# Time-mix and mixture-of-experts kernel: the second time mix in other tiles, VectorE's loop written out, a new order table

## The chip, the cores and the metric

The kernel runs on one core of one Trainium2 chip. The metric is the time of one execution on the device in microseconds (us), taken as the median of several runs. TensorE does the matrix work, VectorE and ScalarE the elementwise work, GpSimd (POOL) a few tiny operations, and SyncE (SP) issues every DMA. Each engine has its own instruction stream; they meet in semaphores only.

## The reference

Input x has 4 sequences of 2048 tokens with 256 channels, all float32. The two halves, each wrapped in a layer norm and a residual:

```python
x = x + _layernorm(_L0_attn_ref(_layernorm(x), ...))
x = x + _layernorm(_L0_ffn_ref(_layernorm(x), ...))

def _L0_attn_ref(x, ...):
    x = x + lif(time_mix(layer_norm(x, ln1_s, ln1_b), ...))
    x = x + lif(channel_mix(layer_norm(x, ln2_s, ln2_b), ...))

def time_mix(x, ...):                     # xx is x shifted by one token
    k, v = (x*tmk + xx*(1-tmk)) @ Wk, (x*tmv + xx*(1-tmv)) @ Wv
    sr = sigmoid((x*tmr + xx*(1-tmr)) @ Wr)
    return sr * wkv(w_decay, u, k, v) @ Wo            # a scan over the tokens

def channel_mix(x, ...):
    k = square(relu((x*tmk + xx*(1-tmk)) @ Wk))       # 256 -> 1024
    return sigmoid((x*tmr + xx*(1-tmr)) @ Wr) * (k @ Wv)

def _L0_ffn_ref(x, ...):                  # 8 heads of 32 channels, 16 experts, best 2 of 16
    t = (x @ Wm + bm).reshape(-1, 32)
    w = softmax(t @ expert_emb); topw, topi = top_k(w, 2)
    eo = gelu(t @ W1[e] + b1[e]) @ W2[e] + b2[e]      # for every expert e
    return (sum of topw * eo over the chosen two).reshape(...) @ Wo + bo
```

`lif` is a leaky integrate-and-fire scan whose output is 1 where a membrane value reaches 1. The kernel computes the membrane without resets, takes its maximum, and only if that reaches the threshold runs a slow redo (`slowly1`, `slowly2`) behind a branch.

## The kernel before

The 2048 tokens are cut into 16 chunks of 128 tokens of all 4 sequences. A chunk passes through four parts: `mix` (first norms, time mix and its scan, the mixing for the second half), `channel` (channel mix, second spiking, the projection into the experts' space, the routing), `experts` (64 turns over 16 experts and 4 pairs of heads, in 16 units of 4) and `tail` (output projection, last norm). The parts of different chunks run beside each other: copy n of the loop holds `mix(n)`, `channel(n-1)`, `experts(n-2)` and `tail(n-3)`. Three passes fill this pipeline (`FIRST`, `FILL1`, `FILL2`), thirteen copies of the loop follow (`MERGED`), then two passes drain it (`DRAIN1`, `DRAIN2`) and one last `tail`.

Nothing schedules this at run time. Every part is a Python generator that yields a label before each step, and `run` walks through a table of labels and lets whichever part stands at that label emit its step. Each engine walks through the same table and emits only its own steps, so a table is the order of every engine at once. On before, each engine's loop over n is a hardware loop (`Fori`) whose body is `MERGED` once.

The labels that matter here. On TensorE: `l0` to `l63` are the first layers of the expert turns into hp (two buffers, L1140), `y0`, `y0_` to `y15_` the second layers of a unit, in two halves, into rp (L1160), `q0`/`q1` the sums of eight units (L1125), `out` the output projection (L1175), `r2`/`r2_` and `f0` to `f3_` the channel mix's first projections, `kv` to `kv3` its second, `t1`, `k`, `v`, `r`, `u` those of the time mix, `t4`, `pj`, `lg`, `wT` those of the routing, `ft`/`ft2` a transpose of the maxima. Projections share one PSUM tile, mp, of two banks. On ScalarE: `e0` to `e63` are the Gelu of a turn, hp to g (L578); `rr`, `g0` to `g3`, `yt`, `th`, `wc` read mp; `ex`, `re`, `ex2` are Exp, Tanh and Exp of the scan; `ra` is the routing's Exp; `cb0`/`cb1` copy rp. On VectorE: `c0` to `c15` weight a unit's result, rp to cw (L983), `z` is the output's bias (L990) and the statistics behind it, `fz` the last norm (L1000), `o dl pq nm y` the scan, `gt li2 ap3 ap4 fl2` the second spiking, `fl` the first one's branch, `d2`/`mx2` the second time mix (L868, L877), `lg rb rc rd` the routing. On SyncE: `w0` to `w15` load a unit's routing weights (4 DMAs each), `sp0` and `sp1` spread the projected tokens into ts (16 DMAs each), `ws` stores the routing weights, `xl`, `xf`, `xb` load tokens.

What holds a step back around the change: turn l(i) needs the Gelu of turn i-2 (hp has two buffers). `y`u needs `c`u-1 (rp is one tile) and `y0` needs `z`, which reads rp too. `mx2` writes c2 and c3, which before it hold t_hi and the routing weights, so it waits for the DMAs of `sp0`, `sp1` and `ws`:

```python
if not first:
    dve.wait_ge(s["ts0_in"], n * HALF_TS)
    dve.wait_ge(s["ts1_in"], n * HALF_TS)
    dve.wait_ge(s["wd_out"], n * 16)
```

Of the kernel before, what the change touches and what calls it, by code (L numbers as in the profile page):

```python
# [38 lines left out]
MERGED = """l0 w0 e0 w1 l1 e1 q1 l2 l3 cb1 out z r2 e2 xl l4 e3 e4 l5 e5 r2_ rr l6 y0 e6 f0 l7 e7 f0_ y0_ l8 g0 f1 l9 e8 c0  # L39
st0 l10 e9 w2 f1_ s0 e10 l11 g1 y1 e11 sm0 y1_ l12 l13 c1 e12 ap0 f2 l14 e13 f2_ l15 w3 y2 s1 y2_ c2 e14 l16 g2  # L40
s2 e15 l17 e16 t1 at y3 d1 mxk y3_ ct l18 e17 f3 l19 e18 e19 f3_ l20 c3 e20 w4 xb l21 y4 y4_ g3 l22 e21 e22 k w5
l23 mxv k_ c4 e23 l24 ke l25 y5 mxr e24 o y5_ n5 w6 e25 dl l26 kv c5 w7 e26 l27 l28 e27 kv1 e28 l29 kv2 e29 l30
s3 l31 e30 fz kv3 gt y6 li2 y6_ xf l32 c6 e31 v e32 l33 l34 v_ ap3 ap4 e33 y7 e34 y7_ ve ex r st r_ c7 re l35
ex2 pq l36 e35 q0 w8 w9 ft2 cb0 l37 fl2 y8 y8_ e36 l38 e37 c8 l39 e38 e39 t4 l40 y9 y9_ nm c9 l41 yt e40 l42 pj
e41 e42 l43 w10 e43 l44 e44 w11 l45 y10 e45 l46 xs e46 l47 y10_ l48 y e47 l49 c10 e48 e49 l50 e50 l51 e51 pj_
l52 w12 th l53 y11 y11_ tl0 e52 e53 tl1 c11 lg l54 e54 l55 y12 w13 y12_ l56 ra rb e55 c12 u e56 l57 y13 l58 rc
e57 sm1 l59 e58 sp0 e59 y13_ l60 w14 e60 l61 l62 c13 e61 y14 e62 w15 y14_ rd wT l63 wc ws u_ e63 c14 sp1 y15 li
y15_ c15 ft fl d2 mx2""".split()
# [2 lines left out]
FILL1 = """xl st0 r2 r2_ rr sm0 f0 f0_ g0 ap0 f1 f1_ g1 s0 s1 f2 f2_ g2 t1 at ct d1 s2 f3 f3_ g3 s3 kv kv1 kv2 mxk mxv mxr
kv3 gt li2 xf k k_ ap3 ke ap4 v v_ ve ft2 o dl ex r fl2 r_ re t4 yt pj pj_ sm1 pq xs ex2 nm th tl0 tl1 lg ra sp0
rb rc y u rd wT wc ws sp1 u_ li ft fl d2 mx2""".split()
FILL2 = """w0 l0 e0 l1 l2 e1 e2 l3 e3 l4 l5 w1 e4 y0 l6 e5 l7 r2 e6 xl r2_ l8 rr e7 y0_ f0 l9 e8 f0_ e9 g0 l10 f1 l11 c0
e10 st0 l12 e11 f1_ g1 l13 y1 y1_ e12 f2 c1 s0 sm0 l14 e13 f2_ l15 y2 ap0 e14 y2_ g2 e15 w2 t1 at l16 ct s1 c2
d1 y3 l17 e16 f3 l18 w3 mxk f3_ e17 w4 e18 y3_ mxv s2 g3 l19 l20 k e19 l21 c3 e20 l22 k_ e21 ke l23 e22 e23 y4
y4_ c4 kv l24 l25 e24 kv1 e25 w5 kv2 s3 kv3 mxr l26 e26 y5 w6 gt y5_ l27 c5 l28 e27 v e28 l29 e29 y6 o l30 l31
e30 v_ xf e31 y6_ l32 ve dl c6 li2 y7 ap3 r w7 e32 l33 l34 ex e33 y7_ e34 r_ re c7 l35 l36 q0 e35 ft2 ex2 cb0 w8
y8 e36 l37 y8_ l38 e37 l39 pq e38 e39 l40 nm l41 c8 y9 ap4 e40 fl2 e41 y9_ l42 w9 xs e42 l43 t4 yt e43 l44 pj
l45 e44 e45 pj_ l46 c9 y th l47 e46 y10 w10 tl0 y10_ e47 c10 l48 e48 w11 l49 l50 e49 tl1 l51 e50 e51 lg l52 w12  # L60
ra y11 y11_ l53 u e52 c11 rb y12 e53 y12_ l54 l55 e54 w13 e55 sp0 c12 l56 w14 l57 e56 l58 y13 e57 l59 e58 rc l60
y13_ e59 l61 e60 e61 rd c13 l62 wT wc l63 sm1 w15 y14 ws y14_ c14 sp1 e62 u_ e63 y15 li y15_ c15 ft fl d2 mx2""".split()
DRAIN1 = """w0 l0 l1 q1 e0 xb e1 l2 cb1 l3 out r2 w1 z e2 e3 l4 l5 e4 e5 r2_ rr l6 y0 f0 l7 e6 e7 f0_ g0 y0_ f1 l8 l9 f1_ e8
c0 e9 y1 l10 g1 e10 f2 f2_ g2 l11 w2 n5 l12 y1_ f3 e11 e12 c1 l13 f3_ e13 g3 l14 s0 e14 l15 e15 y2 y2_ l16 c2
e16 y3 w3 y3_ l17 e17 l18 w4 kv s1 e18 c3 l19 l20 kv1 e19 e20 l21 y4 s2 fz e21 y4_ l22 c4 s3 l23 e22 w5 kv2 l24
e23 l25 kv3 e24 l26 e25 e26 y5 l27 l28 st e27 y5_ e28 l29 gt e29 c5 l30 e30 l31 y6 w6 y6_ e31 xf l32 l33 w7 e32
c6 e33 y7 l34 l35 e34 y7_ c7 l36 e35 e36 li2 l37 w8 ap3 q0 e37 l38 l39 ap4 w9 ft2 cb0 y8 y8_ e38 e39 c8 l40 l41
w10 e40 e41 y9 l42 l43 y9_ fl2 e42 e43 l44 c9 w11 t4 e44 l45 yt l46 y10 e45 e46 y10_ l47 e47 l48 pj c10 pj_ l49
y11 e48 th l50 e49 xs tl0 y11_ tl1 w12 sp0 l51 e50 c11 l52 e51 e52 lg l53 w13 l54 e53 l55 y12 ra e54 y12_ l56
e55 rb e56 c12 y13 l57 l58 e57 rc y13_ l59 c13 w14 w15 e58 l60 e59 y14 l61 e60 l62 y14_ e61 l63 rd e62 wT e63  # L70
c14 y15 y15_ wc c15 ws sp1""".split()
DRAIN2 = """l0 w0 e0 l1 q1 w1 e1 cb1 l2 e2 l3 out e3 l4 l5 z e4 e5 y0 l6 e6 l7 e7 y0_ c0 l8 l9 e8 y1 e9 w2 l10 l11 e10 e11
y1_ l12 c1 e12 l13 y2 l14 e13 e14 l15 w3 y2_ l16 e15 e16 c2 l17 e17 y3 l18 l19 xb y3_ e18 e19 l20 l21 c3 e20 w4
e21 n5 y4 l22 l23 e22 y4_ e23 l24 e24 w5 c4 l25 y5 e25 l26 e26 l27 y5_ e27 c5 l28 w6 l29 e28 w7 y6 l30 e29 e30
fz l31 y6_ l32 e31 c6 l33 y7 y7_ e32 l34 st e33 e34 l35 c7 e35 q0 l36 cb0 l37 y8 w8 e36 e37 l38 e38 l39 y8_ c8
w9 e39 l40 l41 y9 e40 e41 l42 l43 e42 y9_ l44 c9 e43 l45 e44 e45 y10 l46 l47 e46 y10_ e47 w10 l48 l49 c10 y11
e48 e49 w11 l50 l51 y11_ e50 e51 l52 e52 c11 l53 y12 w12 l54 e53 w13 l55 y12_ e54 e55 l56 c12 l57 e56 y13 l58
e57 l59 e58 y13_ l60 e59 c13 l61 e60 y14 e61 w14 l62 e62 l63 e63 y14_ c14 y15 y15_ w15 c15""".split()
# [1141 lines left out]
```

## Time and profile before

| what | value |
|---|---|
| time, median of 3 runs | 2317.15 us (2316.94 to 2319.96) |
| profiled execution: time | 2326.23 us |
| profiled execution: span | 2324.4 us, mean granted clock of TensorE 0.979 |
| TensorE busy | 2121.8 us, 91% |
| VectorE busy | 1447.0 us, 62% |
| ScalarE busy | 1483.1 us, 64% |
| GpSimd busy | 138.8 us, 6% |
| one copy of the loop (from `l0` to the next `l0`) | 135.8 us |
| before the first copy, behind the last | 326.3 us, 232.3 us |

The busy shares are means over the whole run; a copy of the loop has stretches with different limits, and they are read from the stretch. A matmul's end is modelled in this profile, so TensorE's idle time is a lower bound; the step from one start to the next is exact. "Issue" is idle time in which an engine waited for nothing that the profile shows.

### The profile page before, as it was taken

How to read it: one execution, taken by the hardware profiler on the slowest of the kernel's cores; microseconds unless marked ns; L12 is line 12 of the kernel's file. 1: busy time of each engine (PE TensorE's matmuls, PEld its weight loads, DVE VectorE, ACT ScalarE, POOL GpSimd, SP SyncE). 2: the span in 40 equal slices, each digit the busy share in tenths (PEclk: the TensorE clock that was granted, in tenths of full speed). 3: DMA queues.
4: the chain of work that ended last, by engine and by line, in shares of the span. 5: the costliest groups of instructions: out<-in, count | busy, mean ns of one | idle time of the engine just before them, and what ended most of it. 6: DMA issues, size and time to landing. Idle time of an engine off the chain costs nothing. (4 is left out here: it accounts for less than half of the span.)

```text
span 2324.4 us, 32128 instructions
## 1 busy us (share of the span) xinstructions
PE 2121.8 (91%) x9824; PEld 935.4 (40%) x9824; DVE 1447.0 (62%) x1956; ACT 1483.1 (64%) x1520; POOL 138.8 (6%) x333
## 2 busy tenths in 40 slices
...
GB/s 102 9 36 84 71 110 84 110 92 91 111 84 122 81 111 93 87 111 87 122 81 110 94 83 112 90 123 79 110 96 82 113 88 125 77 111 88 118 132 82
DMA packets 119720, 220.44 MB, mean 95 GB/s; under 512 B 34496, under 2 KB 64064, under 8 KB 119616
## 3 DMA queue, kind: packets, MB, share of 16 engines
...
q8 instruction: 20, 0.33, 0.1%
...
## 5 line engine op out<-in xcount | busy, mean ns | idle before, releaser
L578 ACT ACTIVATE g<-hp,b1t 128x1024 f32<-128x1024 f32 x1024 | 1093.2, 1113 | 550.1 <-PE hp L1140 528.1
L1140 PE MATMUL hp<-ts,w1s 128*128 128x512 f32 x2048 | 745.9, 469 | 52.7 <-ACT g L578 47.8
L983 DVE SCALAR_TENSOR_TENSOR cw<-rp,b2t,wbs 128x1024 f32<-128x1024 f32 x256 | 328.4, 1283 | 394.9 <-PE rp L1160 314.1
L1140 PEld LDWEIGHTS hp<-ts,w1s 128*128 128x128 f32 x2048 | 349.5, 189 | 498.4 <-ACT g L578 269.7
L1160 PE MATMUL rp<-g,w 128*32 128x512 f32 x4096 | 508.9, 602 | 24.4 <-DVE comb L990 11.9
L1049 PE MATMUL mp<-c,fwk 128*128 128x512 f32 x512 | 245.2, 603 | 9.2 <-ACT AT L502 4.9
L1089 PE MATMUL mp<-c,fwv 128*128 128x512 f32 x512 | 229.4, 592 | 1.3 <-ACT c L551 1.3
L1160 PEld LDWEIGHTS rp<-g,w 128*32 128x32 f32 x4096 | 101.3, 109 | 279.7 <-issue 241.8
L1089 PEld LDWEIGHTS mp<-c,fwv 128*128 128x128 f32 x512 | 96.8, 189 | 102.1 <-issue 97.2
L1049 PEld LDWEIGHTS mp<-c,fwk 128*128 128x128 f32 x512 | 94.4, 190 | 105.8 <-issue 80.3
L1125 PE MATMUL rp<-cw,stack 128*32 128x512 f32 x1024 | 118.2, 602 | 3.3 <-DVE cw L983 2.8
L1049 PE MATMUL mp<-s,wo 128*128 128x512 f32 x128 | 67.7, 656 | 46.1 <-DVE last_y L846 42.7
L837 DVE RECIPROCAL s<-s 128x1024 f32<-128x1024 f32 x16 | 104.7, 6544 | 0.1
L890 DVE COPY c<-last_v 128x8 f32<-128x8 f32 x16 | 2.8, 175 | 159.8 <-PE mp L1089 159.8
L551 ACT ACTIVATE c<-mp 128x1024 f32<-128x1024 f32 x64 | 65.4, 1022 | 42.1 <-PE mp L1049 41.8
L885 DVE TENSOR_TENSOR c<-c 128x1024 f32<-128x1024 f32 x64 | 78.0, 1219 | 16.3 <-ACT c L551 13.0
L877 DVE SCALAR_TENSOR_TENSOR c<-c,vecs,AT 128x512 f32<-128x512 f32 x64 | 43.8, 746 | 61.0 <-DMA ts<-c 60.9
L1049 PE MATMUL mp<-c,fwr 128*128 128x512 f32 x128 | 64.0, 627 | 12.7 <-DVE c L877 12.7
L1049 PE MATMUL mp<-s,wk 128*128 128x512 f32 x128 | 62.9, 618 | 5.2 <-DVE s L801 3.6
L801 DVE SCALAR_TENSOR_TENSOR s<-s,vecs,AT 128x512 f32<-128x512 f32 x96 | 67.2, 745 | 0.5
L1049 PE MATMUL mp<-s,wv 128*128 128x512 f32 x128 | 59.9, 593 | 2.4 <-ACT s L518 2.4
L1049 PE MATMUL mp<-c,wm 128*128 128x512 f32 x128 | 59.9, 593 | 1.8 <-ACT c L554 1.8
...
## 6 DMA issues: line engine op xcount, KB each, us to landing
wbs<-wd SPq DMA_DIRECT2D x1024, 128.0 KB, 2.6
ts<-c SPq DMA_DIRECT2D x512, 64.0 KB, 2.0
...
```

The costliest lines, as they stand in the source:

```text
L551: sc.activation(kk[r], mp[:, :, :], ACT.Relu).then_inc(s["relu"], 1)
L578: sc.activation(g[:, i % GS], hp[i % 2][:, :, :], ACT.Gelu, bias=b1t[:, e:e + 1]).then_inc(s["g_ok"], 1)
L801: q.did(ve.scalar_tensor_tensor(blk(dst, k), blk(D, k), vec(m, k), before(blk(AT, k)), ALU.mult, ALU.add))
L837: q.did(ve.reciprocal(DEN, DEN))
L877: q.did(ve.scalar_tensor_tensor(blk(dst, k), blk(D2, k), vec(tm, k), before(blk(AT2, k)), ALU.mult, ALU.add))
L885: ve.tensor_tensor(kk[r], kk[r], kk[r], ALU.mult).then_inc(s["sq"], 1)
L983: ve.scalar_tensor_tensor(cw[:, u % CW], rp[:, :, :], b2t[:, gg:gg + 1], wbs[:, i], ALU.add, ALU.mult).then_inc(s["c_ok"], 1)
L1049: t = te.matmul(mp[:, m, :], w[:, k, c:c + P], rhs[:, k, :], start=k == 0, stop=k == nk - 1)
L1089: t = te.matmul(mp[:, h, :], fwv[:, k, h * P:(h + 1) * P], kk[r][:, k % 2, :], start=k == 0, stop=k == FB - 1)
L1125: t = te.matmul(rp[HD * r:HD * r + HD, c, :], stack[:, :], cw[:, (r // 2) * NG + gg, r % 2, :], start=gg == 0, stop=gg == NG - 1)
L1140: t = te.matmul(hp[i % 2][:, h, :], w1s[:, e, :], ts[:, 2 * q + h, :], start=True, stop=True)
L1160: t = te.matmul(rp[HD * j:HD * j + HD, i, :], w2[:, EG * gg + j, :], g[:, (EG * u + j) % GS, i, :], start=True, stop=True)
```

## The change

Three things are changed. First, the tiles of the second time mix: its difference D2 and its two outputs XR2 and XK2 lie in s3, s4 and s7, tiles of the time mix's own chain whose contents are used up by then, in place of c1, c2 and c3. With that its waits for the channel part's transposes and DMAs go, and other steps get waits on what now lies in these tiles: `re`, `rr`, `g0`, `ap0` and `gt`. Second, VectorE's loop over n is a Python loop: its instructions stand thirteen times one after the other, redo code included (1771 instructions before, 6707 now, a copy of 411); the other engines keep their hardware loop. Third, all tables but `FIRST` hold a new order.

```diff
-MERGED = """l0 w0 e0 w1 l1 e1 q1 l2 l3 cb1 out z r2 e2 xl l4 e3 e4 l5 e5 r2_ rr l6 y0 e6 f0 l7 e7 f0_ y0_ l8 g0 f1 l9 e8 c0
...
+MERGED = """l0 e0 l1 e1 w0 q1 l2 cb1 l3 e2 r2 r2_ e3 l4 e4 l5 xl out e5 rr w1 z l6 l7 n5 e6 f0 st0 f0_ g0 e7 l8 xb y0 y0_ fz
...
-        D2, XR2, XK2, TH2 = seg(c1), seg(c2f), seg(c3f), seg(c1)
+        D2, XR2, XK2, TH2 = seg(s3), seg(s4), seg(s7), seg(c1)
...                                              # ScalarE: re
+                if not first:
+                    act.wait_ge(s["fk_ps"], n * 4)
                 q.did(sc.activation(TH, mseg, ACT.Tanh, scale=0.5))
...                                              # ScalarE: rr, g0 to g3
-                act.wait_ge(s["mix2"], m * MIX2 + 4)
+                if not first:
+                    act.wait_ge(s["wt_ps"], m)
...
-                    if r == 2 and not first:
+                    if r == 0 and not first:
                         act.wait_ge(s["ts0_in"], m * HALF_TS)
                         act.wait_ge(s["ts1_in"], m * HALF_TS)
...                                              # VectorE: ap0
+                if not first:
+                    dve.wait_ge(s["r2_ps"], n)
...                                              # VectorE: d2, mx2
-                if not first:
-                    dve.wait_ge(s["wt_ps"], n)
...
-                if not first:
-                    dve.wait_ge(s["ts0_in"], n * HALF_TS)
-                    dve.wait_ge(s["ts1_in"], n * HALF_TS)
-                    dve.wait_ge(s["wd_out"], n * 16)
...                                              # VectorE: gt
+                if not first:
+                    dve.wait_ge(s["wd_out"], m * 16)
...
-            with dve.Fori(3, NCH) as n:
+            for n in range(3, NCH):
                 run(MERGED, mix(n), channel(n - 1), experts(n - 2), tail(n - 3))
...                                              # TensorE: r2, f0 to f3
-                yield from project(fwr, halves(c2f), "r2_ps", "r2", "r2_", m)
+                yield from project(fwr, halves(s4), "r2_ps", "r2", "r2_", m)
...
-                    yield from project(fwk, halves(c3f), "fk_ps", f"f{r}", f"f{r}_", m, 2 * r)
+                    yield from project(fwk, halves(s7), "fk_ps", f"f{r}", f"f{r}_", m, 2 * r)
```

What the new order does at three places. Tiles are named without their numbers (s for s1 to s7, c for c1 to c6).

TensorE, head of the loop, behind `q1`; before:

```order
L1140 MATMUL hp<-ts,w1s 128x512 x2
...
L1175 MATMUL rp<-fo,comb 128x256 x8
...
L1049 MATMUL mp<-c,fwr 128x512 x2
...
L1140 MATMUL hp<-ts,w1s 128x512 x2
...
L1049 MATMUL mp<-c,fwr 128x512 x2
...
L1140 MATMUL hp<-ts,w1s 128x512 x2
L1160 MATMUL rp<-g,w 32x512 x4
```

The same place now:

```order
L1141 MATMUL hp<-ts,w1s 128x512 x2
...
L1050 MATMUL mp<-s,fwr 128x512 x2
...
L1050 MATMUL mp<-s,fwr 128x512 x2
...
L1176 MATMUL rp<-fo,comb 128x256 x8
...
L1050 MATMUL mp<-s,fwk 128x512 x4
...
L1161 MATMUL rp<-g,w 32x512 x8
```

Both halves of `r2` have moved ahead of `out`, and `y0 y0_` behind both halves of `f0`.

VectorE, from the first spiking's last step to `z`, with the loop's end between them; before:

```order
L859 SCALAR_TENSOR_TENSOR last_v<-s 128x8
L868 TENSOR_TENSOR c<-AT 128x1024
L872 REGISTER_ALU
L877 SCALAR_TENSOR_TENSOR c<-c,vecs,AT 128x512 x4
L1008 REGISTER_ALU
L1008 COMPARE_AND_BRANCH
L990 TENSOR_TENSOR comb<-rp,bo_b 128x1024
```

The same place now:

```order
L864 SCALAR_TENSOR_TENSOR last_v<-s 128x8
L871 TENSOR_TENSOR s<-AT 128x1024
L876 SCALAR_TENSOR_TENSOR s<-s,vecs,AT 128x512 x4
L991 TENSOR_TENSOR comb<-rp,bo_b 128x1024
L657 BN_STATS stats_f<-comb 128x6 x4
```

The loop's count and its branch are gone, and the mix writes s tiles.

ScalarE, from `ve` (the copy of v out of mp) to the Gelu behind `ex2`; before:

```order
L521 COPY s<-mp 128x1024
L524 ISA
L525 ACT_TABLE_LOAD
L525 ACTIVATE A<-s 128x8x128
L526 ACTIVATE s<-s 128x1024
L529 ACTIVATE s<-mp 128x1024
L533 ACTIVATE s<-s,uw 128x512 x2
...
L578 ACT_TABLE_LOAD
L578 ACTIVATE g<-hp,b1t 128x1024
```

The same place now:

```order
L525 ACT_TABLE_LOAD
L525 ACTIVATE A<-s 128x8x128
L526 ACTIVATE s<-s 128x1024
...
L581 ACT_TABLE_LOAD
L581 ACTIVATE g<-hp,b1t 128x1024
...
L588 COPY comb<-rp 128x512
...
L531 ACTIVATE s<-mp 128x1024
L535 ACT_TABLE_LOAD
L535 ACTIVATE s<-s,uw 128x512 x2
...
L581 ACT_TABLE_LOAD
```

Four turns' Gelu and `cb0` stand between the Exp of `ex` and the Tanh of `re`, with two table loads more.

## Rows read from the trace of the kernel before

**Rows 1.** Stretches: us; busy of TensorE, its loads, VectorE, ScalarE, GpSimd; clock; DMA.

```profile
185.50:326.30 140.80, 130.45 (x568) 54.48 (x567) 85.38 (x110) 94.89 (x96) 5.47 (x16) 0.96 0.31 89
...
1141.60:1277.40 135.80, 130.30 (x615) 58.12 (x614) 89.65 (x122) 92.73 (x95) 7.83 (x18) 1.00 0.35 99
```

**Rows 2.** The same columns: one copy of the loop cut in two at `gt`.

```profile
1141.60:1214.40 72.80, 71.09 (x301) 33.72 (x304) 35.26 (x61) 43.70 (x45) 5.21 (x9) 1.00 0.30 84
1214.40:1277.40 63.00, 59.21 (x318) 24.40 (x310) 54.39 (x61) 49.03 (x50) 2.62 (x9) 1.00 0.40 116
```

**Rows 3.** Waits of the whole run: us in total, times, longest.

```profile
DVE c L877 <- DMA ts<-c: 60.9, 15, 5.1
...
DVE comb L990 <- issue: 41.7, 12, 3.8
...
DVE tick L649 <- issue: 35.0, 32, 3.3
...
PE mp L1049 <- DVE c L877: 12.7, 15, 5.1
PE rp L1160 <- DVE comb L990: 11.9, 13, 1.3
```

**Rows 4.** Timeline, VectorE, one seam: start, us, instruction, idle before it and releaser.

```profile
1277.35 1.28 DVE L983 SCALAR_TENSOR_TENSOR cw<-rp,b2t,wbs 128x1024 f32<-128x1024 f32 x1 [0.66 <-PE rp L1160]
...
1280.51 1.23 DVE L868 TENSOR_TENSOR c<-AT 128x1024 f32<-128x1024 f32 x1
1285.75 2.74 DVE L877 SCALAR_TENSOR_TENSOR c<-c,vecs,AT 128x512 f32<-128x512 f32 x4 [4.01 <-DMA ts<-c]
1292.33 1.22 DVE L990 TENSOR_TENSOR comb<-rp,bo_b 128x1024 f32<-128x1024 f32 x1 [3.84 <-issue]
```

**Rows 5.** Timeline, TensorE, the same seam.

```profile
1283.29 3.62 PE L1175 MATMUL rp<-fo,comb 128*128 128x256 f32 x16
1287.29 1.98 PE L1049 MATMUL mp<-c,fwr 128*128 128x512 f32 x4 [0.39 <-DVE c L877]
...
1291.35 1.03 PE L1140 MATMUL hp<-ts,w1s 128*128 128x512 f32 x2
1293.70 1.06 PE L1160 MATMUL rp<-g,w 128*32 128x512 f32 x8 [1.32 <-DVE comb L990]
```

**Rows 6.** Timeline, TensorE, second part of the copy before that seam.

```profile
1216.66 1.88 PE L1049 MATMUL mp<-s,wv 128*128 128x512 f32 x4
...
1243.62 0.73 PE L1140 MATMUL hp<-ts,w1s 128*128 128x512 f32 x2 [0.74 <-ACT g L578]
1244.28 1.07 PE L1160 MATMUL rp<-g,w 128*32 128x512 f32 x8
```

**Rows 7.** Timeline, SyncE's DMA issues, end of that copy.

```profile
1259.27 10.04 SPq L323 DMA_DIRECT2D ts<-c  x16
1269.57 3.92 SPq L349 DMA_DIRECT2D wbs<-wd  x8
...
1274.23 10.03 SPq L323 DMA_DIRECT2D ts<-c  x16
```

**Rows 8.** Timeline, VectorE, behind the jump over the redo code in the fill.

```profile
189.69 0.15 DVE L649 COPY tick<-tick 128x1 f32<-128x1 f32 x1 [3.26 <-issue]
```

**Rows 9.** Timeline, ScalarE, at the scan's Exp.

```profile
1222.24 1.28 ACT L525 ACT_TABLE_LOAD   x1
1223.54 1.06 ACT L525 ACTIVATE A<-s 128x1024 f32<-128x1024 f32 x1
```

**Rows 10.** Timeline, VectorE, four of the units' weightings (`c7`, `c8`, `c11`, `c14`).

```profile
1223.10 1.28 DVE L983 SCALAR_TENSOR_TENSOR cw<-rp,b2t,wbs 128x1024 f32<-128x1024 f32 x1
...
1234.52 1.28 DVE L983 SCALAR_TENSOR_TENSOR cw<-rp,b2t,wbs 128x1024 f32<-128x1024 f32 x1 [0.62 <-PE rp L1160]
...
1255.82 1.28 DVE L983 SCALAR_TENSOR_TENSOR cw<-rp,b2t,wbs 128x1024 f32<-128x1024 f32 x1 [0.33 <-PE rp L1160]
...
1273.82 1.28 DVE L983 SCALAR_TENSOR_TENSOR cw<-rp,b2t,wbs 128x1024 f32<-128x1024 f32 x1 [2.44 <-DMA wbs<-wd]
```

More of the change, by code:

```diff
@@ L43 @@
[L43 to L47, printed above, removed]
@@ L48 @@
-y15_ c15 ft fl d2 mx2""".split()
+MERGED = """l0 e0 l1 e1 w0 q1 l2 cb1 l3 e2 r2 r2_ e3 l4 e4 l5 xl out e5 rr w1 z l6 l7 n5 e6 f0 st0 f0_ g0 e7 l8 xb y0 y0_ fz
+sm0 e8 f1 l9 s0 c0 e9 ap0 l10 f1_ l11 y1 y1_ g1 e10 f2 e11 c1 l12 l13 f2_ e12 e13 l14 g2 w2 l15 e14 y2 e15 w3
+y2_ t1 at st c2 d1 l16 mxk l17 ct y3 y3_ f3 e16 e17 l18 l19 c3 e18 f3_ e19 s1 g3 l20 w4 l21 y4 w5 mxv y4_ k s2
+e20 l22 e21 l23 k_ e22 mxr e23 l24 c4 l25 ke e24 y5 y5_ e25 kv w6 l26 l27 e26 kv1 l28 e27 l29 kv2 e28 s3 e29 l30
+l31 kv3 e30 o c5 l32 dl y6 e31 y6_ gt v e32 l33 l34 w7 c6 e33 v_ e34 l35 li2 xf ap3 ve l36 ap4 y7 e35 ex y7_ r
@@ L49 @@
+ft2 l37 c7 w8 q0 e36 l38 fl2 e37 l39 r_ cb0 pq e38 y8 e39 y8_ re w9 ex2 l40 e40 c8 y9 y9_ nm l41 c9 l42 e41 e42
+l43 e43 w10 l44 l45 e44 y10 e45 l46 y10_ l47 e46 l48 e47 t4 y c10 l49 e48 sm1 yt w11 l50 xs e49 pj e50 l51 pj_
+l52 e51 th l53 tl0 y11 y11_ e52 e53 tl1 c11 lg l54 y12 y12_ l55 e54 l56 ra e55 w12 u rb u_ e56 l57 e57 l58 c12
+y13 rc l59 e58 y13_ l60 e59 w13 l61 c13 e60 y14 e61 l62 l63 e62 sp0 w14 rd li y14_ c14 e63 wT y15 wc w15 y15_
+c15 ft ws fl d2 mx2 sp1""".split()
 FIRST = """xl st0 sm0 ap0 t1 at ct d1 mxk mxv mxr pb0 k k_ ke v v_ ve o dl pb1 ex r r_ re ex2 pq nm y pb2 u u_ li ft sm1 fl
@@ L50 @@
 d2 mx2""".split()
[L51 to L75, printed above, removed]
@@ L76 @@
-w9 e39 l40 l41 y9 e40 e41 l42 l43 e42 y9_ l44 c9 e43 l45 e44 e45 y10 l46 l47 e46 y10_ e47 w10 l48 l49 c10 y11
-e48 e49 w11 l50 l51 y11_ e50 e51 l52 e52 c11 l53 y12 w12 l54 e53 w13 l55 y12_ e54 e55 l56 c12 l57 e56 y13 l58
-e57 l59 e58 y13_ l60 e59 c13 l61 e60 y14 e61 w14 l62 e62 l63 e63 y14_ c14 y15 y15_ w15 c15""".split()
+FILL1 = """r2 xl r2_ st0 sm0 rr f0 f0_ g0 ap0 t1 at ct d1 f1 f1_ g1 f2 f2_ s0 g2 f3 f3_ s1 g3 s2 mxk k k_ ke s3 mxv mxr o
+dl kv kv1 kv2 kv3 gt v xf li2 v_ ap3 ve r ap4 ft2 fl2 ex r_ pq re ex2 t4 yt pj nm xs pj_ th sm1 tl0 tl1 y lg ra
```

29 lines of the change are left out of this document (26 added, 3 removed).

## The prediction

> **What bounds the kernel now.** I read the stretches first. The run is a fill, thirteen equal copies of the loop of some 135.8 us, and two drain passes; one copy has TensorE busy for 130.3 of 135.8 us at a granted clock of 1.00, which is the 2.4 GHz level, so what a change can win in the thirteen copies is a few us each and not a tenth of the run [rows 1]. Cut at `gt`, the two parts of a copy differ. In the first 72.8 us TensorE is busy for 71.1 and VectorE for 35.3: TensorE alone is the bound. In the last 63.0 us TensorE has 59.2 and VectorE 54.4, and VectorE's chain (`gt`, `li2`, `c7`, `pq`, `c8`, `nm`, `y`, `tl`, routing, `c13`) runs nearly without a hole: two engines are close to the bound together [rows 2]. A saving on VectorE in the first part is therefore worth nothing unless TensorE was waiting for just that instruction, and a delay on VectorE in the second part is worth nearly its full length.
>
> Then the waits. TensorE waits for `z` (the tile comb, L990) in all thirteen copies, 11.9 us in sum, and for the second time mix (L877) 12.7 us in 15 places, 5.1 of them once in the fill. Behind these two stand VectorE's own waits: 60.9 us in 15 places for the ts DMAs before L877, and 41.7 us in 12 places of "issue" before `z` [rows 3]. The seam of a copy shows the chain: `c15` ends at 1278.63, `fl` and `d2` at 1281.74, then 4.01 us for the ts DMAs, the mix until 1288.49, then 3.84 us in which VectorE waits for nothing that the profile shows, and `z` only at 1292.33 [rows 4]. TensorE has `out` at 1283.29, `r2` at 1287.29 after 0.39 us idle, and the half unit `y0` only at 1293.70 [rows 5].
>
> **The change, part by part.**
>
> *Seam, TensorE.* From `l6` to `y0` 2.35 us pass (1291.35 to 1293.70); where nothing is waited for, the same step takes 0.66 (1243.62 to 1244.28) [rows 5, 6]. That is 1.69 us, and with the 0.39 before `r2` 2.08. The sum of the waits gives less (11.9/13 = 0.92 and (12.7-5.1)/14 = 0.54) [rows 3], since a matmul's end is modelled; I take 2.0. In the new order `r2` and `r2_` stand before `out`, and `y0` behind `f0_ l8`. Without the DMA wait the mix starts at 1281.8; the half that `r2` reads takes half of 2.74 us, so it is there at 1283.2, while TensorE comes to `r2` at 1283.29, when `out` started before [rows 4, 5]. That is even; I charge 0.2. `out` then ends some 4.6 us later (two halves of `r2` at 1.7 and two l at 0.5), `z` takes 1.22, and `y0` is due some 5 us behind the end of `out`, so `z` is covered by 3.6 us. Result: -1.8 per copy, 13 x 1.8 = -23.4 us. Bounds per copy: 0 (something else is late there) and -2.1.
>
> *The waits that move.* The DMA wait goes from the mix to the Relu `g0` on ScalarE, behind which `e7` queues. The spread that it waits for is issued from 1274.23 on in the copy shown; the DMA wait of the mix ended at 1285.75 [rows 4, 7]. `g0` is due about 18 us after the seam at 1277.4, so near 1296: covered by 10 us, and 0. If that cover were gone, `e7` and then `l9` would be late by what is missing. `ap0` waits for `r2_`, which ends some 14 us before it is due; `rr`, `re` and `gt` wait for things done a copy earlier: 0.
>
> *VectorE in 13 copies.* The 41.7 us of "issue" before `z` belong to the jump back to the loop's head; straight code has none [rows 3]. All of it lies in the first part of a copy, where VectorE is idle half the time [rows 2], and its only price to TensorE, the wait on `z`, is counted above. So 0 more. Register work of the loop goes too, which no row separates: between 0 and a few tenths of a us per copy, and I take 0.
>
> The two jumps over the redo code stay in each copy. They cost 1.02 us each ((35.0-3.3)/31) in the loop and about that in five of the six places outside it, but 3.26 us once in straight code, at the end of the fill [rows 3, 8]. I take 1.02. *The Trainium skill, "Runtime: NRT & Kernel Launch", section "Instruction fetch mechanics", says that prefetch runs straight on and that a taken branch to a target outside the present window must wait for a fetch, and that full unrolling is therefore preferred. The row before `z` agrees with its first half; but every copy holds two such branches of its own, and by this rule the 3.26 us could be met in any copy.* That is a rival below.
>
> *ScalarE's order.* Before, `ex re ex2` stood together, between two table loads of 1.28 us; now `e36 e37 cb0 e38 e39` stand between `ex` and `re`, so that the table is changed twice more: 2 x 1.28 = 2.57 us of ScalarE per copy, 33.4 us in all [rows 9]. Covered, it costs 0; fully exposed, 33.4. *The Trainium skill, "ScalarE: Activation LUTs", section "What ACT_TABLE_LOAD costs", adds a drain of 1.38 us to each load. The trace does not show it: the load begins at 1222.24 and the next activation at 1223.54 [rows 9]. With it the upper end would be 69 us.*
>
> *The second part.* VectorE's order has `c6` before `li2` and `fl2` before `pq`. Before, `c7` started at 1223.10, 6.4 us after `v` at 1216.66 [rows 6, 10]; now `li2` waits for `c6`, which waits for the end of `y6_`, and `l35 l36` stand before `y7`, so I get `c7` 7.8 us after `v`. `c7` to `c8` took 11.4 us (1223.10 to 1234.52) [rows 10]; now, without waits for the Exp between, 10.9. `c8` so comes 0.85 us later. From `c8` to `c11` VectorE's order is the same as before: `nm c9 y c10 tl0 tl1 c11`, 21.3 us. From the end of `c11` to the seam the chain runs over SyncE: `w13`, sixteen ts DMAs of 10.04 us, `w14`, its landing, `c14`: from 1257.10 to 1273.82, 16.7 us [rows 7, 10]. Then `c14` 1.28, `y15 y15_` 1.9, `ft` 0.2: 20.1, where before 20.3 passed until 1277.4. TensorE has its own debts there: `y9` now has only `l40` before it and waits some 1.3 us for `c8`, and `l41` to `l45` stand in a row, where each l after the second waits for an activation; against that `l48` to `l51`, four in a row before, are broken up by `t4`. I take +0.6 per copy (0.85 less 0.2), 13 x 0.6 = +7.8 us. Bounds: +2.57 (the table loads exposed) and -1.4 (see the second rival).
>
> *The rest of the first part* keeps the runs of l as they were (two between halves of a projection): 0, give or take 0.5 per copy. *Fill and drain*: the same seam comes twice more, 2 x 0.54 = -1.1; the orders differ otherwise, and the fill's last pass has 10 us of TensorE idle [rows 1]: bounds -10 and +8.
>
> Sum: -23.4 + 7.8 - 1.1 = -16.7 us. The profiled execution took 2326.23 us (span 2324.4), 9 us above the median of the runs, 2317.15; the difference is taken off the median: 2300.
>
> **Rivals.**
>
> *The second part shortens too.* In the copy shown the row at 1243.62 has TensorE idle for 0.74 us behind an activation [rows 6]; the second part has 63.0 - 59.2 = 3.8 us of such holes [rows 2]. If the new places of `t4`, `pj`, `u` and the l take 1.4 us of them instead of costing 0.6: 13 x 2.0 = 26 less, 2274. For it: `u_` no longer waits for `wc`. Against: VectorE's and SyncE's chains above allow little.
>
> *The table loads are exposed.* Place: `e36` to `e43`, where about 14 us of ScalarE (five activations, `cb0`, `re`, `ex2`, four loads) stand against 11 us of TensorE. If the hp buffers are never refilled before `q0`, `e40` sets `l42` and then `y10`, `c10`, and all of 2.57 counts instead of 0.6: 13 x 2.0 = +26, 2326, slower. From 1.8 us per copy on it takes the whole gain of the seam. Against: `q0` and `r_` are 5 us of TensorE without an l.
>
> *The jumps miss.* If `fl` costs 3.26 in all copies, the second mix is 2.24 us late, `r2` with it: 13 x 2.24 = +29, 2329, slower. For it, one case in six of straight code [rows 3, 8]; against, five in six.
>
> *Nothing moves.* The wait on `z` is gone, and `r2`, now early, waits for the mix instead, since `c15` is late by `c14`'s DMA wait of 2.44 us [rows 10], which has only `wT` before `y15` to hide behind. With 1.3 us of this in each copy the gain is gone: 2317.
>
> **How the numbers follow.** Forecast 0.46, own range 2288 to 2312; second part shorter 0.22; table loads 0.12; jumps 0.07; nothing 0.13. A change of less than 0.2% (4.6 us) can't be told from none here. Faster: 0.46 + 0.22 = 0.68; same: 0.13 and the edge of the first, 0.14; slower: 0.18. The range 2268 to 2325 takes in the second rival and most of the first slow one.
>
> **What would show it.** Right: no "issue" before `z`, no DMA wait before the second mix, `r2` within 0.3 us of the second of two l, six table loads in a copy instead of four, copies of 134.6 us, 13 loads more to Exp. Wrong: copies of 135.8 with a wait of `y9`, `y10` or `y15` for cw that is longer than 2 us; `tick` after a jump at 3 us; TensorE behind activations for over 3 us between `q0` and `y10`; or a wait of `g0` for ts.

## The result and the profile after

The changed kernel takes 2294.99 us (median of 4 runs, 2291.39 to 2299.29); the kernel before, run beside it, 2318.56 (2316.94 to 2320.86). The ratio is 0.9897, 95% interval 0.9877 to 0.9917: 1.0% faster. The forecast was 2300, range 2268 to 2325. The profiled executions are 2326.23 us before and 2291.39 after, the fastest of its four.

The stretches run from one start of `l0` on TensorE to the next, in us of the profiled executions; "mean of a copy" is the thirteen copies over 13:

| | to first `l0` | second fill pass | 13 copies | mean of a copy | first drain pass | rest | span |
|---|---|---|---|---|---|---|---|
| before | 185.5 | 140.8 | 1765.8 | 135.8 | 126.1 | 106.2 | 2324.4 |
| after | 176.2 | 135.6 | 1753.7 | 134.9 | 117.9 | 106.2 | 2289.6 |

So of 34.8 us between these two executions the copies give 12.1, and fill and drain 22.7. The forecast had it the other way: 15.6 and 1.1. The medians of the runs lie only 23.6 us apart: the profiled execution of before took 7.7 us more than its kernel's median, that of after 3.6 less. The thirteen copies of after are not alike: eight take 133.9 to 134.2, the others 135.4 to 137.3.

The stretches of after that answer to [rows 1, 2], with the same columns: the second fill pass, one copy, that copy cut at `gt`, the first drain pass.

```profile
176.20:311.80 135.60, 126.36 (x569) 55.88 (x567) 84.98 (x107) 96.10 (x98) 11.13 (x16) 0.96 0.34 96
1256.20:1390.40 134.20, 129.08 (x617) 58.24 (x616) 89.81 (x121) 95.25 (x97) 13.54 (x18) 1.00 0.34 100
1256.20:1328.20 72.00, 71.69 (x312) 34.51 (x315) 36.70 (x63) 43.37 (x45) 5.35 (x9) 1.00 0.33 93
1328.20:1390.40 62.20, 57.39 (x309) 23.73 (x301) 53.12 (x59) 51.88 (x52) 8.19 (x9) 1.00 0.36 107
2065.50:2183.40 117.90, 113.71 (x576) 51.85 (x575) 54.22 (x79) 80.89 (x80) 1.20 (x2) 1.00 0.39 110
```

In the first part TensorE now has 0.3 us of holes where it had 1.7. The second part still has 4.8 of 62.2. The drain pass has 4.2 us of holes; before, the same pass had 8.6:

```profile
2092.10:2218.20 126.10, 117.50 (x578) 51.20 (x574) 54.29 (x79) 81.19 (x80) 1.21 (x2) 0.99 0.34 101
```

The waits of after, in the columns of [rows 3]:

```profile
DVE comb L991 <- PE rp L1176: 113.2, 16, 10.2
...
PE rp L1161 <- DVE cw L984: 46.2, 46, 3.4
...
PE mp L1050 <- DVE s L876: 10.0, 3, 5.1
...
PE rp L1161 <- DVE comb L991: 0.5, 1, 0.5
```

The three waits that the change aims at are gone: no ts DMA before the mix, no "issue" before `z` (it now waits for `out`), and TensorE's waits for `z` are down from 11.9 us to 0.5. One wait has grown: TensorE waits 46.2 us for cw, where before it waited 4.9:

```profile
PE rp L1160 <- DVE cw L983: 4.9, 8, 1.5
```

The seam on VectorE, which answers to [rows 4]: the mix starts right behind `d2`.

```profile
1256.27 1.28 DVE L984 SCALAR_TENSOR_TENSOR cw<-rp,b2t,wbs 128x1024 f32<-128x1024 f32 x1 [2.05 <-PE rp L1161]
...
1259.43 1.23 DVE L871 TENSOR_TENSOR s<-AT 128x1024 f32<-128x1024 f32 x1
1260.69 2.74 DVE L876 SCALAR_TENSOR_TENSOR s<-s,vecs,AT 128x512 f32<-128x512 f32 x4
1270.43 1.22 DVE L991 TENSOR_TENSOR comb<-rp,bo_b 128x1024 f32<-128x1024 f32 x1 [6.99 <-PE rp L1176]
```

And on TensorE, [rows 5]: `r2`, two l, `out`, then (left out here) two l and `f0`, then `l8` and `y0`, without one idle time between them.

```profile
1262.25 3.70 PE L1050 MATMUL mp<-s,fwr 128*128 128x512 f32 x8
1265.38 1.49 PE L1141 MATMUL hp<-ts,w1s 128*128 128x512 f32 x4
1266.70 3.62 PE L1176 MATMUL rp<-fo,comb 128*128 128x256 f32 x16
...
1274.11 1.04 PE L1141 MATMUL hp<-ts,w1s 128*128 128x512 f32 x2
1275.08 1.93 PE L1161 MATMUL rp<-g,w 128*32 128x512 f32 x16
```

The second part of that copy on TensorE, [rows 6]: `l40`, `y9`, then `l41` to `l45`, and at the end `y15`.

```profile
1347.07 0.74 PE L1141 MATMUL hp<-ts,w1s 128*128 128x512 f32 x2
1348.66 1.92 PE L1161 MATMUL rp<-g,w 128*32 128x512 f32 x16 [0.84 <-DVE cw L984]
1350.52 0.72 PE L1141 MATMUL hp<-ts,w1s 128*128 128x512 f32 x2
1351.63 0.72 PE L1141 MATMUL hp<-ts,w1s 128*128 128x512 f32 x2 [0.39 <-ACT g L581]
...
1388.51 1.92 PE L1161 MATMUL rp<-g,w 128*32 128x512 f32 x16 [1.83 <-DVE cw L984]
```

From `l40` to `y9` 1.59 us pass, where 0.66 do without a wait, and the l behind it stand 1.0 apart. These are the debts that the prediction named. `y15` waits because `c14` is late, and `c14` because its weights are: SyncE issues `w14` (with `w15`) behind the 10 us of `sp0`, [rows 7, 10].

```profile
1366.88 5.26 SPq L349 DMA_DIRECT2D wbs<-wd  x8
1372.33 10.04 SPq L323 DMA_DIRECT2D ts<-c  x16
1382.63 3.93 SPq L349 DMA_DIRECT2D wbs<-wd  x8
```

```profile
1387.17 1.28 DVE L984 SCALAR_TENSOR_TENSOR cw<-rp,b2t,wbs 128x1024 f32<-128x1024 f32 x1 [1.27 <-DMA wbs<-wd]
```

**The copies that are longer.** Two of them, the ninth and the tenth, have a late jump each: behind the jump over the redo code VectorE stands for longer than the usual 1.0 us. Its timeline:

```profile
1395.87 0.15 DVE L652 COPY tick<-tick 128x1 f32<-128x1 f32 x1 [3.47 <-issue]
...
1613.75 0.69 DVE L826 TENSOR_SCALAR A<-A 128x1024 f32<-128x1024 f32 x1 [2.64 <-issue]
```

The first delays the mix, and TensorE waits 2.35 us before `r2`; the second lies behind the jump, and `y9` comes 2.6 us later than in the eighth copy. In three others (the first, second and fourth) the granted clock falls after TensorE's idle time before `y15`. TensorE's timeline there, and the stretches before, in and behind the fall (granted clock: third number from the right):

```profile
581.58 2.98 PE L1161 MATMUL rp<-g,w 128*32 128x512 f32 x16 [1.80 <-DVE cw L984]
```

```profile
578.50:581.50 3.00, 1.22 (x12) 0.42 (x4) 1.76 (x3) 1.84 (x3) 0.00 (x0) 1.00 0.81 234
582.40:585.60 3.20, 3.20 (x16) 1.15 (x9) 1.00 (x1) 0.00 (x0) 0.00 (x0) 0.50 0.45 104
585.80:589.00 3.20, 3.20 (x30) 0.95 (x33) 2.09 (x7) 2.07 (x2) 0.00 (x0) 1.00 0.43 104
```

For 3.4 us the clock is at 1.2 GHz instead of 2.4, and `y15` with its second half takes 2.98 us instead of 1.92. The idle time before `y15` is 2.14, 1.80 and 2.08 us in these three copies. In the other ten it is 1.50 to 1.83 us, and the clock stays as it is. The first copy has a second fall of 3.4 us at its head.

### The profile page after: what moved, and what is told of

Same layout as the page of the kernel before. It is cut to its first block and busy times, and to the rows that moved or that the text cites. A ratio compares the mean times of both kernels' runs of the same rounds, so it can differ in the third digit from the quotient of the medians.

```text
span 2289.6 us, 31300 instructions
## 1 busy us (share of the span) xinstructions
PE 2099.3 (92%) x9824; PEld 938.9 (41%) x9824; DVE 1448.3 (63%) x1956; ACT 1515.1 (66%) x1546; POOL 213.2 (9%) x333
## 5 line engine op out<-in xcount | busy, mean ns | idle before, releaser
L1141 PE MATMUL hp<-ts,w1s 128*128 128x512 f32 x2048 | 738.5, 471 | 26.4 <-ACT g L581 22.9
L1161 PE MATMUL rp<-g,w 128*32 128x512 f32 x4096 | 509.0, 604 | 47.1 <-DVE cw L984 46.2
L1141 PEld LDWEIGHTS hp<-ts,w1s 128*128 128x128 f32 x2048 | 358.7, 190 | 403.1 <-issue 190.8
L1050 PE MATMUL mp<-s,fwk 128*128 128x512 f32 x512 | 244.1, 605 | 5.9 <-ACT AT L502 2.4
L1050 PEld LDWEIGHTS mp<-s,fwk 128*128 128x128 f32 x512 | 93.7, 191 | 121.3 <-issue 98.1
L1126 PE MATMUL rp<-cw,stack 128*32 128x512 f32 x1024 | 117.9, 602 | 5.2 <-DVE cw L984 5.2
L450 POOL TENSOR_TENSOR tiny_c<-rs,one 128x4 f32<-128x4 f32 x16 | 10.1, 634 | 891.9 <-DVE last_v L913 891.9
L1050 PE MATMUL mp<-s,wo 128*128 128x512 f32 x128 | 62.2, 630 | 33.0 <-DVE last_y L851 22.2
L991 DVE TENSOR_TENSOR comb<-rp,bo_b 128x1024 f32<-128x1024 f32 x16 | 19.6, 1225 | 113.2 <-PE rp L1176 113.2
L884 DVE TENSOR_TENSOR c<-c 128x1024 f32<-128x1024 f32 x64 | 78.0, 1220 | 11.5 <-ACT c L554 10.9
L1050 PE MATMUL mp<-s,fwr 128*128 128x512 f32 x128 | 63.6, 640 | 10.1 <-DVE s L876 10.0
```

The source lines that it names most:

```text
L884: ve.tensor_tensor(kk[r], kk[r], kk[r], ALU.mult).then_inc(s["sq"], 1)
L991: ve.tensor_tensor(z, otok, bo_b[:, :].rearrange("p (o c) -> p o c", o=1).to_broadcast([P, B, C]), ALU.add).then_inc(s["fin"], 1)
L1050: t = te.matmul(mp[:, m, :], w[:, k, c:c + P], rhs[:, k, :], start=k == 0, stop=k == nk - 1)
L1126: t = te.matmul(rp[HD * r:HD * r + HD, c, :], stack[:, :], cw[:, (r // 2) * NG + gg, r % 2, :], start=gg == 0, stop=gg == NG - 1)
L1141: t = te.matmul(hp[i % 2][:, h, :], w1s[:, e, :], ts[:, 2 * q + h, :], start=True, stop=True)
L1161: t = te.matmul(rp[HD * j:HD * j + HD, i, :], w2[:, EG * gg + j, :], g[:, (EG * u + j) % GS, i, :], start=True, stop=True)
```

## The experiments

All times are medians of four to eleven runs; each ratio is against the kernel before on the same chip (2318 to 2321 us). "Copy" is the median of the second to the thirteenth copy of the profiled execution, and the three columns behind it the medians of its parts: from `l0` to `f1` (the seam's head), to `v`, to the next `l0`.

| kernel | us | ratio (95%) | copy | to `f1` | to `v` | to `l0` |
|---|---|---|---|---|---|---|
| before | | | 135.8 | 22.62 | 52.45 | 60.76 |
| changed | 2294.99 | 0.9897 (0.9877, 0.9917) | 134.1 | 20.78 | 52.05 | 61.18 |
| 13 copies alone | 2307.80 | 0.9949 (0.9935, 0.9962) | 134.8 | 21.68 | 52.45 | 60.66 |
| tiles alone | 2295.78 | 0.9895 (0.9880, 0.9910) | 134.1 | 20.88 | 52.44 | 60.75 |
| tiles + 13 copies, old tables | 2294.30 | 0.9887 (0.9872, 0.9903) | 134.0 | 20.89 | 52.43 | 60.69 |
| changed, old fill and drain tables | 2306.91 | 0.9945 (0.9931, 0.9958) | 134.2 | 20.79 | 52.07 | 61.20 |
| changed, old loop table | 2282.73 | 0.9834 (0.9821, 0.9847) | 134.0 | 20.88 | 52.43 | 60.70 |
| the same, hardware loop | 2283.33 | 0.9836 (0.9823, 0.9850) | 134.1 | 20.88 | 52.44 | 60.75 |
| changed, `sp0` before `w13` | 2321.49 | 1.0005 (0.9996, 1.0014) | 137.0 | 20.77 | 52.06 | 63.90 |
| tiles + 13 copies, `e34` moved | 2325.04 | 1.0023 (1.0013, 1.0032) | 136.5 | 20.88 | 52.43 | 63.13 |
| changed, `sp0` in two parts | 2278.51 | 0.9824 (0.9811, 0.9838) | 133.3 | 20.77 | 52.06 | 60.51 |
| changed, hardware loop | 2283.41 | 0.9847 (0.9833, 0.9860) | 134.3 | 20.80 | 52.06 | 61.38 |
| changed, old tiles | 2383.36 | 1.0273 (1.0259, 1.0287) | 141.0 | 27.65 | 52.04 | 61.25 |
| two parts, hardware loop | 2276.09 | 0.9815 (0.9802, 0.9829) | 133.5 | 20.76 | 52.07 | 60.70 |

**The 13 copies alone.**

```diff
-            with dve.Fori(3, NCH) as n:
+            for n in range(3, NCH):
```

> The kernel before with VectorE's loop written out 13 times, and nothing else. Theory: the 3.5 us of issue before z go, z ends about 3.5 us earlier, and y0 no longer waits for it, while the second mix keeps its 4 us of DMA wait and r2 its 0.4 us: 1.5 us less per copy, 13 x 1.5 = 20 us, about 0.9% less than before (2298). Rival (the parts work only together): no change, within 5 us of before.

A gain of 12.4 us, some 60% of what was expected. TensorE's wait on `z` goes, and with it 0.94 us of the seam, but `r2` keeps its own:

```profile
PE rp L1160 <- DVE comb L990: 0.5, 1, 0.5
...
DVE c L877 <- DMA ts<-c: 63.3, 15, 5.5
...
PE mp L1049 <- DVE c L877: 14.5, 15, 5.1
```

**The tiles alone**, in the old order and with the hardware loop (the diff of the change without its tables and without its loop):

```diff
-        D2, XR2, XK2, TH2 = seg(c1), seg(c2f), seg(c3f), seg(c1)
+        D2, XR2, XK2, TH2 = seg(s3), seg(s4), seg(s7), seg(c1)
```

> The kernel before with the second mix in s3, s4 and s7 and the waits that go with them, old order, VectorE's loop kept. Theory: the mix starts 4 us earlier, so z comes 4 us earlier in spite of the 3.5 us at the jump, and neither r2 nor y0 waits: 1.7 to 2.0 us less per copy, 22 to 26 us, about 1.0% less than before (2293 to 2296). Tiles and unrolling would then be two ways to the same gain. Rival (the parts work only together): within 5 us of before; rival (the gains add): 5 us or less, the rest with the jump.

As expected: the tiles alone bring all that the whole change brings. The seam is 1.74 us shorter, and the wait on `z` is gone although the loop still jumps back: since the mix is done earlier, `z` waits for `out` instead.

```profile
DVE comb L991 <- PE rp L1176: 61.1, 16, 8.3
```

**Tiles and 13 copies, all tables old** (the two diffs above together).

> The changed kernel with all tables of before: tiles and unrolling, old order. Theory: the seam's gain of about 2.0 us per copy without the 0.9 us that the new order loses in the second part of a copy, but without what the new fill and drain tables gain: 2290 to 2300, within 0.3% of the changed kernel. Rival (the new order is what gains): 15 us or more above the changed kernel, near 2315.

Equal to the changed kernel and to the tiles alone: neither the new order as a whole nor, once the tiles are in and the order is the old one, the 13 copies bring anything.

**The changed kernel with the old fill and drain tables** (`FILL1`, `FILL2`, `DRAIN1`, `DRAIN2` of before).

> The changed kernel with FILL1, FILL2, DRAIN1 and DRAIN2 of before; the loop's table stays new. Theory by the traces: up to the first l0 9 us, in the fill's last pass 5 us and in the first drain pass 8 us come back, 22 us in all: 2315, and the 13 copies stay at 134 us each. Rival (tiles and unrolling, not these tables, shortened fill and drain): within 6 us of the changed kernel.

12 us slower than the changed kernel, about half of the 22 expected. The profiled stretches say where: 3.9 us to the first `l0`, 3.8 in the second fill pass, 4.9 in the first drain pass. And since it has the tiles and the old fill and drain, it should have equalled the kernels with the old tables, but it takes 11 to 13 us more: that much the new loop table costs where VectorE's loop is written out. With the hardware loop it costs nothing that can be told from none (2283.41 against 2283.33), as runs below show.

**The changed kernel with the old loop table** (`MERGED` of before, all else of the change), and the same with the hardware loop.

> The changed kernel with the loop's table of before and the new tables for fill and drain. Theory now: the loop's old table runs at 134.0 us a copy without disturbed copies (134.9 on average with the new one), and the new fill and drain tables keep their 12 us: 2282, about 1.6% less than before and 0.5% less than the changed kernel. Rival (the fill and drain tables gain only with the loop's table they were made with): 2294, as the old order had.

> The same with VectorE's hardware loop kept. Theory: with the new tiles nobody waits for what the jump delays, so unrolling is worth 0 to 2 us: 2282 to 2284. Rival (the jump costs here too): 12 us more than with the loop written out, 2294.

Both as expected: 2282.73 and 2283.33. The new tables of fill and drain are kept, the new one of the loop undone, and 12 us are gained on the changed kernel. With the old loop table no copy but the first is longer than 134.3: no late jump, and behind the first copy no fall of the clock. That says also what the 13 copies are worth there: 0.6 us, inside the intervals.

**The transfer before `w13`.**

```diff
-y13 rc l59 e58 y13_ l60 e59 w13 l61 c13 e60 y14 e61 l62 l63 e62 sp0 w14 rd li y14_ c14 e63 wT y15 wc w15 y15_
+y13 rc l59 e58 y13_ l60 e59 sp0 w13 l61 c13 e60 y14 e61 rd li y14_ c14 l62 l63 e62 w14 wT e63 y15 wc w15 y15_
```

> The changed kernel with two edits to the loop's table, at the end of a copy: l62 and l63 behind y14_ and before y15, and sp0 before w13. Theory: the 1.9 us that TensorE stands before y15 for c14 are what the new loop table loses at the end of a copy, and what lets the clock fall there in some copies: 1.0 to 1.9 us less per copy, 13 to 25 us less than the changed kernel (2270 to 2282), no clock drop at the copies' ends. Rival (VectorE's chain up to c13 and li sets the end of a copy anyway): within 4 us of the changed kernel.

A miss, by some 40 us. SyncE's issues, then VectorE, then TensorE:

```profile
1245.89 10.05 SPq L323 DMA_DIRECT2D ts<-c  x16
1256.20 7.76 SPq L349 DMA_DIRECT2D wbs<-wd  x12
```

```profile
1260.71 1.28 DVE L984 SCALAR_TENSOR_TENSOR cw<-rp,b2t,wbs 128x1024 f32<-128x1024 f32 x1 [2.88 <-DMA wbs<-wd]
```

```profile
1262.05 2.47 PE L1161 MATMUL rp<-g,w 128*32 128x512 f32 x16 [2.63 <-DVE cw L984]
```

The 10 us now stand before three units' weights, so `c13` waits 2.88 us for its own and `y14` for `c13`, an earlier place with nothing to hide it. The last part grows by 2.7 us. A share of that is the clock: in seven of the thirteen copies it falls to 1.2 GHz about this place, and of the other six the four without a late jump take 135.5 to 136.0 us.

**Two more table loads, in the old order.**

```diff
-... c6 e31 v e32 l33 l34 v_ ap3 ap4 e33 y7 e34 y7_ ve ex r st r_ c7 re l35
+... c6 e31 v e32 l33 l34 v_ ap3 ap4 e33 y7 y7_ ve ex r st r_ c7 e34 re l35
```

> The changed kernel with all tables of before, but in the loop e34 stands between ex and re on ScalarE, so that the table of activations is changed twice more per copy, as in the new order; nothing else. Theory (mostly hidden): 0.3 to 0.6 us per copy, 4 to 8 us above the old order's 2294. Rival (exposed): 2 x 1.28 us per copy, 33 us, 2327.

Another miss, and the rival right: +31 us, 2.4 per copy, nearly both loads in full (2 x 1.28). ScalarE, then TensorE:

```profile
1219.95 1.28 ACT L581 ACT_TABLE_LOAD   x1
1221.24 1.11 ACT L581 ACTIVATE g<-hp,b1t 128x1024 f32<-128x1024 f32 x1
1222.26 1.02 ACT L531 ACTIVATE s<-mp 128x1024 f32<-128x1024 f32 x1
1223.29 1.28 ACT L535 ACT_TABLE_LOAD   x1
```

```profile
1222.41 0.74 PE L1141 MATMUL hp<-ts,w1s 128*128 128x512 f32 x2 [0.90 <-ACT g L581]
...
1228.48 0.72 PE L1141 MATMUL hp<-ts,w1s 128*128 128x512 f32 x2 [1.56 <-ACT g L581]
```

The loads stand before the Gelu that TensorE needs next, so `l36` (for `e34`) and `l37` (for `e35`) wait. The edit also puts `e34` itself, 1.11 us, behind `ex`, where ScalarE stands idle for 1.16 us without the edit; the two were not tried apart. The activation starts 1.29 us after its load, which takes 1.28: of the drain of 1.38 us that the prediction cited from the Trainium skill, "ScalarE: Activation LUTs", section "What ACT_TABLE_LOAD costs", this row shows nothing either.

**The transfer in two parts.** Eight ts DMAs before `w13`, eight (`sq0`) before `w14`, and `l62 l63` before `y15`:

```diff
-y13 rc l59 e58 y13_ l60 e59 w13 l61 c13 e60 y14 e61 l62 l63 e62 sp0 w14 rd li y14_ c14 e63 wT y15 wc w15 y15_
+y13 rc l59 e58 y13_ l60 e59 sp0 w13 l61 c13 e60 y14 e61 rd li y14_ c14 l62 l63 e62 sq0 w14 wT e63 y15 wc w15 y15_
...
-                spread(m, 0)
+                spread(m, 0, (0, 1))
+                yield "sq0"
+                spread(m, 0, (2, 3))
```

> The changed kernel, but the sixteen ts DMAs on SyncE before w14 (10 us) are issued as two steps: eight (t_hi) before w13, eight (t_lo, step sq0) before w14; and l62 l63 stand behind y14_, before y15. Theory (the end of a copy is set by SyncE's chain c11, w13, ts DMAs, w14, c14, y15): w14 lands some 5 us earlier, c14 no longer waits for wbs, the wait of TensorE before y15 (2.28 us between wT and y15) shrinks to 1.0 to 1.5, c13 stays on time since only 5 us stand before w13: -0.9 us per copy, about 2283 (2278 to 2288). Rival, that the 10 us only move: w13 or y14 is late instead, as when the sixteen stood ahead of w13 as one piece: 2295 or more.

As expected, and a little more. SyncE, VectorE and TensorE:

```profile
1224.06 4.99 SPq L323 DMA_DIRECT2D ts<-c  x8
1229.31 1.87 SPq L351 DMA_DIRECT2D wbs<-wd  x4
1231.23 4.95 SPq L323 DMA_DIRECT2D ts<-c  x8
1236.43 3.92 SPq L351 DMA_DIRECT2D wbs<-wd  x8
```

```profile
1240.98 1.28 DVE L986 SCALAR_TENSOR_TENSOR cw<-rp,b2t,wbs 128x1024 f32<-128x1024 f32 x1
```

```profile
1242.79 1.92 PE L1163 MATMUL rp<-g,w 128*32 128x512 f32 x16 [0.94 <-ACT g L583]
```

`c14` starts without a wait, and `y15` waits for a Gelu half as long as before for `c14`. In the thirteen copies the clock falls only once, behind the late jump of the tenth copy (3.48 us of idle time before `y9`). So the end of a copy was set by SyncE's chain, as the prediction had it. Which share belongs to the two parts and which to the moved `l62 l63` was not separated.

**The hardware loop in the changed kernel** (the first diff undone).

> The changed kernel with VectorE's hardware loop kept instead of 13 copies. Theory (the jump back is hidden once r2 and out stand between it and y0): copies within 0.3 us of the changed kernel's, 2290 to 2297; the wait 'issue' before z is back at some 3.4 us per copy, TensorE does not wait for z. Rival, the loop's jump back still delays z and with it y0 (by 0.9 us per copy, the wait on z of the kernel before): 2307.

The kernel is faster than with 13 copies: 2283.41 (2282.89 to 2290.18) against 2291.39 to 2299.29, below the whole of what was expected. The jump back stays hidden: `z` waits for `out` and for nothing else.

```profile
DVE comb L991 <- PE rp L1176: 111.9, 16, 9.9
```

The late jumps of the ninth and tenth copies are gone, and the clock falls in the first copy only. The other four kernels with 13 copies and the new loop table all show late jumps in just these two copies (one of them in the sixth too), those with 13 copies and the old loop table in none. So they go with the written-out code of this table; what it is in that code was not tried.

With the two runs on the old loop table this gives four kernels that share the new tiles and the new fill and drain tables. Three of them take 2283 us: the old loop table with either loop, and the new one with the hardware loop. Only the changed kernel, the new loop table in 13 copies, takes 2295. So the 12 us belong to that pair and not to the new loop table alone. In the changed kernel's profile two late jumps (4.8 us) and the clock's falls in the second and fourth copy (2.7 us) are what the hardware loop does not have; that profile is of the fastest run, and what made the others slower still was not profiled.

**The old tiles in the new order.**

```diff
-        D2, XR2, XK2, TH2 = seg(s3), seg(s4), seg(s7), seg(c1)
+        D2, XR2, XK2, TH2 = seg(c1), seg(c2f), seg(c3f), seg(c1)
```

> The changed kernel's order and its 13 copies, but the second mix keeps its old tiles and waits (ts DMAs on SyncE before the mix). Theory (the tiles pay for the order): r2, now ahead of out, waits for the mix, which waits for the ts DMAs; out is issued behind it, so 3 to 5 us of TensorE idle per copy, 13 x 4 = +52, 2335 to 2365. Rival, the order itself is what gains and the DMA wait is hidden: 2307 or less.

The theory is right and its size too small: 6.9 us per copy, all of it before `f1`. In each of the copies from the second on `r2` waits, by 3.1 to 5.0 us, and the clock falls. VectorE, TensorE, and TensorE's clock in and behind `r2`:

```profile
1315.51 2.74 DVE L877 SCALAR_TENSOR_TENSOR c<-c,vecs,AT 128x512 f32<-128x512 f32 x4 [4.61 <-DMA ts<-c]
```

```profile
1317.06 6.63 PE L1049 MATMUL mp<-c,fwr 128*128 128x512 f32 x8 [4.58 <-DVE c L877]
```

```profile
1318.00:1322.50 4.50, 4.50 (x7) 1.85 (x6) 0.24 (x1) 0.00 (x0) 0.00 (x0) 0.50 0.98 248
1323.20:1326.00 2.80, 2.80 (x14) 2.21 (x13) 0.00 (x0) 1.82 (x2) 0.00 (x0) 1.00 0.37 117
```

The wait of 4.58 us was foreseen; that `r2` behind it runs at 1.2 GHz and takes 6.63 us instead of 3.70 was not.

**Two parts and the hardware loop together**, the last run.

> The changed kernel with the sixteen ts DMAs in two parts and l62 l63 before y15 (as the run with the parts), and VectorE's hardware loop kept. Theory (the 13 copies bring only the late jumps, 2.2 and 2.6 us in the eleventh and twelfth time slice, and the loop's jump back costs a few tenths per copy, in the kernel with the whole spread 134.2 instead of 134.0): copies of 133.3 to 133.5, 2270 to 2276 against 2278.5 with 13 copies. Rival, with y15 no longer waiting the jump back at the seam is exposed (3.4 us before z): 2285 or more.

2276.09 us (2273.68 to 2279.00), copies of 133.5 and no late jump: the fastest kernel of all, 1.85% under the kernel before and 0.8% under the changed one. Against the same with 13 copies (2278.51) the intervals overlap.

## Why the prediction was right, and where not

*The seam* was right in mechanism and size: -1.84 us in the median copy against -1.8, with `r2` at no idle time. But it gave too many reasons for it. The new order was to cover `z`; the tiles alone do that (-1.74). The new order even needs them: without them the kernel takes 88 us more (2383.36 - 2294.99).

*The second part* was worked out nearly to the tenth: `c7` starts 7.5 us behind `v` (7.8 forecast), `c7` to `c8` takes 10.9 (10.9), and from the end of `c11` (1236.17) to the seam (1256.16) 20.0 (20.1). The part grew by 0.42 in the median copy, and by 1.0 in the mean of all thirteen (+0.6 forecast). *The first part* gained 0.4 where 0 stood.

*Fill and drain* is the term that was mis-sized: -1.1 was forecast, with -10 as its end, and the profiled executions show -22.7. The new tables of these passes bring about 12 of it (by both runs that exchange them). The prediction had seen the 10 us of idle TensorE in the fill [rows 1], and read neither the drain passes nor the new tables step by step. The tiles bring some 2 us in the second fill pass and 2 to 3 in the first drain pass, where 0.54 stood for each of two seams: with the old tables and the old tiles these passes take 140.8 to 141.1 and 124.9 to 126.1 us, with the new tiles 138.5 to 139.4 and 122.8 to 124.4. What is left lies before the first `l0`, where the profiled executions with the old tables differ by 5.6 us among themselves (179.9 to 185.5, the kernel before); how much of it is the change is not shown.

*Unrolling, 0* holds in the old order only once the tiles are in (+0.6 and +1.5 us, inside the intervals). Alone it gives 12 us, the wait on `z`. In the new order it costs 11.6 us (2294.99 - 2283.41; with the transfer in two parts 2.4, where the intervals overlap). *The jumps* rival had its place and price right (late by 2.45 us in the ninth copy), but not its number: 2 places of 26. So signs of being wrong did show in single copies: `tick` at 3.47 us once, and a wait of `y9` or `y15` for cw over 2 us three times (3.40, 2.14 and 2.08). The Trainium skill, "Runtime: NRT & Kernel Launch", section "Instruction fetch mechanics", says that kernels prefer full unrolling where possible, since a taken branch breaks the prefetch. These runs bear that out where TensorE waits for what stands behind the jump (12 us), and not in the new order.

*The table loads* stand two more in a copy, as forecast. That they were not exposed in full can be read from the second part's +0.42. The run that moves `e34` shows that it could have been 2.4. Whether the l that stand 1.0 apart owe something to the loads in the new order was not tried.

So the forecast, 5 us above the result, came out with some luck, by two errors of opposite sign. The loop gained 12.1 us where 15.6 stood: undisturbed copies would have given 22, and five disturbed ones, for which the sum had no term, took 10 back. Fill and drain gained more than forecast, about 12 us by the new tables alone.
